# Mixture of experts: bias rows weighed by POOL, gates of four groups in four column tiles, x scaled by POOL

**Trace summary.** How to read it: one execution, slowest core, us unless ns; L and a number is a source line. 1 busy time by engine, 2 the same in 40 slices (tenths; PEclk the granted TensorE clock), 3 DMA queues, 4 the chain that set the end, 5 groups by cost and what they waited for, 6 DMA issues and landing times.

```text
span 396.2 us, 9523 instructions
## 1 busy us (share of the span) xinstructions
PE 339.0 (86%) x3350; PEld 247.7 (63%) x3354; DVE 264.1 (67%) x725; ACT 218.7 (55%) x440; POOL 126.4 (32%) x197
## 2 busy tenths in 40 slices
PE   2475789999979999999999999968999999738854
PEld 0353678787743777777667677746777776524632
DVE  6676669998646544752543525487788989468794
ACT  2234357777835755344434343325766677946884
POOL 8425052263550112011010010126656566512232
PEclk9989589999979999999999999989999999965699
DMA  6658885553180003810171100023445440000011
GB/s 192 161 157 194 205 221 139 172 139 121 32 262 5 0 2 71 171 25 2 40 210 30 33 6 0 0 67 104 121 136 152 127 125 5 2 0 7 25 32 45
DMA packets 51415, 35.05 MB, mean 88 GB/s; under 512 B 38360, under 2 KB 45872, under 8 KB 51376
## 3 DMA queue, kind: packets, MB, share of 16 engines
q1 hardware_dynamic: 42928, 31.83, 30.2%
q10 hardware_dynamic: 8448, 2.71, 2.9%
HBM read 24.60 MB, written 9.44 MB: 86 GB/s over the span
## 4 chain that ended last, share of the span: by engine, by line
PE 60%; DVE 23%; ACT 5%; DMA 4%; issue 4%; ACTq 2%; SPq 1%; DVEq 0%
PE ps_h L1550 15%; PE ps_ym L1560 14%; DVE negs L1105 9%; PE ps_vn L996 5%; PE ps_s L961 4%; PE ps_e L979 4%; DMA x_all<-in_x 3%; PE ps_oy L1031 2%; PE ps_s L957 2%; PE ps_oy L1021 1%; PE ps_tf L1952 1%; DMA q_rows<-q_dram 1%; DVE negs L1113 1%; PE ps_b L1577 1%; DVE gu L1813 1%
## 5 line engine op out<-in xcount | busy, mean ns | idle before, releaser
L1105 DVE TENSOR_REDUCE negs<-ps_s 128x8 f32<-128x1024 f32 x64 | 77.8, 1219 | 13.7 <-PE ps_s L961 12.8
L1177 ACT ACTIVATE probs<-ps_e 128x512 f32<-128x512 f32 x128 | 69.4, 594 | 16.3 <-PE ps_e L979 15.2
L1463 DVE SCALAR_TENSOR_TENSOR x_all<-ps_ym,c_g,x_all 128x128 f32 (+1 forms) x128 | 36.0, 345 | 63.2 <-PE ps_ym L1560 63.0
L1560 PEld LDWEIGHTS ps_ym<-w,hid 128*128 128x128 f32 x512 | 60.8, 192 | 9.2 <-issue 6.7
L1676 ACT ACTIVATE hid<-ps_h,b 128x512 f32<-128x512 f32 x64 | 43.2, 684 | 35.8 <-PE ps_h L1550 34.3
L1550 PE MATMUL ps_h<-tok_t,w 128*128 (+1 forms) x128 | 62.3, 610 | 0.0
L1560 PE MATMUL ps_ym<-w,hid 128*128 128x128 f32 x512 | 62.2, 276 | 0.0
L961 PE MATMUL ps_s<-k_rows,q_rows 96*128 96x128 bf16 x512 | 47.4, 229 | 4.1 <-DVE rest L713 1.9
L961 PEld LDWEIGHTS ps_s<-k_rows,q_rows 96*128 96x128 bf16 x512 | 37.8, 103 | 13.7 <-issue 5.0
L979 PE MATMUL ps_e<-q_rows,k_rows 128*128 128x128 bf16 x512 | 44.2, 225 | 0.4
L979 PEld LDWEIGHTS ps_e<-q_rows,k_rows 128*128 128x128 bf16 x512 | 35.1, 101 | 4.8 <-issue 1.5
(11 more groups left out here) (217 smaller groups left out, 551.7 us busy)
## 6 DMA issues: line engine op xcount, KB each, us to landing
k_rows<-k_dram SPq DMA_DIRECT2D x32, 288.0 KB
q_rows<-q_dram SPq DMA_DIRECT2D x32, 288.0 KB
k_dram<-parts SPq DMA_DIRECT2D x35, 128.0 KB, 2.6
q_dram<-parts SPq DMA_DIRECT2D x18, 128.0 KB, 2.2
w<-in_w SPq DMA_DIRECT2D x16, 128.0 KB, 2.7
ctx_t<-in_ctx_t SPq DMA_DIRECT2D x4, 256.0 KB, 6.9
out<-x_all SPq DMA_DIRECT2D x16, 64.0 KB, 1.5
x_all<-in_x ACTq DMA_DIRECT2D x1, 768.0 KB, 11.2
```

Of the source, the lines that this page charges most:

```text
L1105: dve.tensor_reduce(negs[:, b % 2, pair * PAIR:(pair + 1) * PAIR], ps_s[pair][:].rearrange("p n (h k) -> p (n h) k", h=HQ), AX_X, ALU.max, ...
L1177: act.activation(probs[:, s, q, :], ps_e[:, q % 2, :], ACT.Exp, scale=SCALE).then_inc(exp_done, 1)
L1463: dve.scalar_tensor_tensor(out=batch_of(x_all, g * G + j), in0=ps_y[:, e % 2, j * D:(j + 1) * D], scalar=c_g[:, j, e:e + 1], in1=batch_of( ...
L1560: last = pe.matmul(ps_y[:, e % 2, j * D:(j + 1) * D], hid[:, (e % 2) * M + m, j * P:(j + 1) * P], w2[:, e, m, :], start=(m == 0), stop=(m ...
```

**Timings so far.**

- time, median of 3 runs: 397.13 us (395.75 to 400.73)
- span of the profiled execution: 396.2 us
- PE (TensorE matmul) busy: 339.0 us (86%)
- DVE (VectorE) busy: 264.1 us (67%)
- ACT (ScalarE) busy: 218.7 us (55%)
- POOL (GpSimd) busy: 126.4 us (32%)
- 128 to 136 us: PE, DVE, ACT, POOL busy: 8.00, 5.53, 6.70, 1.16 us
- 164 to 192 us (28 us in the experts stage): PE, DVE, ACT, POOL busy: 28.00, 14.10, 12.01, 2.17 us
- L1463 (DVE adds an expert's output), idle before: 63.2 us, 63.0 of it until PE's `ps_ym`

**Reference program.**

```python
t = x * jax.lax.rsqrt(jnp.mean(x * x, axis=-1, keepdims=True) + RMS_EPS) * norm_weight
tokens = t.reshape(-1, D)
gate_logits = tokens @ gate_w.T                              # (2048, 8)
gate_scores, expert_idx = jax.lax.top_k(gate_logits, TOP_K)  # TOP_K = 2
routing_weights = jax.nn.softmax(gate_scores, axis=-1)
combine = jnp.zeros((T, E)).at[jnp.arange(T)[:, None], expert_idx].add(routing_weights)
def body(acc, params):
    W1, B1, W2, B2, c = params
    h = jax.nn.gelu(tokens @ W1.T + B1, approximate=False)   # 128 -> 256
    o = h @ W2.T + B2                                        # 256 -> 128
    return (acc + c[:, None] * o, None)
...
x = x + _L0_ffn_ref(_layernorm(x, axis=-1), ...)             # what is added to is x, and the part's input is its layernorm
```

**Modification.** The bias term is no longer made on TensorE. `b2` is loaded as one row of 8 x 128 values spread over all partitions, and POOL (`weigh_biases`) multiplies each expert's row by the expert's weight and sums over the 8 experts into the group's part of `tk`, 15 operations of 128x512 a group; VectorE adds the sum to `x_all` at expert 6 instead of 3. The gate weights are padded from 8 to 32 columns; the gate products of all four groups are issued together, each into its own 32 partitions of one bank, copied by one ScalarE instruction, and turned by four turnings of 128x128. The scaling and offset of x, 16 operations on VectorE, become 8 operations on POOL. Declarations of semaphores are left out of the diff below.

```diff
@@ -456,8 +456,8 @@
             "w1": sb("w1", [P, E, HID], F32), "w2": sb("w2", [P, E, M, D], F32), "ffn_w": sb("ffn_w", [P, 3, F], F32),
-            "gate_w": sb("gate_w", [P, E], F32), "norm_w": sb("norm_w", [P, 1], F32),
-            "b1": sb("b1", [P, E * M], F32), "b2": sb("b2", [E, D], F32),
+            "gate_w": sb("gate_w", [P, VW], F32), "norm_w": sb("norm_w", [P, 1], F32),
+            "b1": sb("b1", [P, E * M], F32),
@@ -642,6 +644,7 @@
                 pool.memset(c["magic"][:, n:n + 1], value).then_inc(consts, 1)
             pool.memset(c["zero"][:], 0.0).then_inc(consts, 1)
+            pool.memset(c["gate_w"][:], 0.0).then_inc(c["gate_clear"], 1)
             pool.wait_ge(made, 4)
@@ -940,7 +943,9 @@
             if layer == 0:
-                for key in ("gate_w", "norm_w", "b1", "b2"):
+                sp.wait_ge(c["gate_clear"], 1)
+                sp.dma_start(c["gate_w"][:, 0:E], t["gate_w"]).then_inc(c["gate_in"], 16)
+                for key in ("norm_w", "b1"):
                     sp.dma_start(c[key][:], t[key]).then_inc(c["gate_in"], 16)
@@ -1327,10 +1332,11 @@
         mark, sel = sb("mark", [P, 2, B], F32), sb("sel", [P, 2, B, E], F32)
         diff, ex, den, wt = sb("diff", [P, B], F32), sb("ex", [P, B], F32), sb("den", [P, B], F32), sb("wt", [P, 2, B], F32)
-        lg_t = c["probs"][0:E, 0]
+        lg_t = c["probs"][:, 0, 0, :]
         comb = sb("comb", [P, B, E], F32)
         hid = sb("hid", [P, 2 * M, GT], F32)
-        c_g, c_t = sb("c_g", [P, G, E], F32), sb("c_t", [E, GT], F32)
+        c_g, b2_rows = sb("c_g", [P, G, E], F32), sb("b2_rows", [P, E, D], F32)
+        product = c["o_t"][:].rearrange("p s (j d) -> p (s j) d", d=D)
         ps_q = ph.enter_context(nc.psum_tensor("ps_q", [P, GT], F32))
@@ -1370,6 +1377,9 @@
         def on_gpsimd(pool):
+            def spread(tile, g):
+                return tile[:, g * G:(g + 1) * G].unsqueeze(2).to_broadcast([P, G, D])
             for b in range(B - 2, B + 2):
@@ -1377,13 +1387,46 @@
             pool.tensor_copy(rank[:], rank_i[:]).then_inc(rank_ready, 1)
             tokens.root(pool, NG - 1)
+            pool.wait_ge(tk_ready, B + 2)
             for g in range(NG):
+                x_g = x_all[:, g * G:(g + 1) * G, :]
+                pool.tensor_tensor(x_g, x_g, spread(tokens.x_scl, g), ALU.mult).then_inc(x_added, 1)
+                pool.wait_ge(x_added, 2 * g + 1)
+                pool.tensor_tensor(x_g, x_g, spread(tokens.x_off, g), ALU.add).then_inc(x_added, 1)
+            def leave_keys(g):
                 pool.wait_ge(k_copied, 2 * (g + 1))
                 pool.tensor_tensor(k_rest[g], k_full[:, g], k_parts[:, g, 0], ALU.subtract).then_inc(k_rest_ready, 1)
-            with pool.Fori(0, NG - 1) as g:
+            def weigh_biases(g, experts):
+                for e in experts:
+                    n = g * (2 * E - 1) + max(2 * e - 1, 0)
+                    weights = comb[:, g * G:(g + 1) * G, e].unsqueeze(2).to_broadcast([P, G, D])
+                    row = b2_rows[:, e, :].unsqueeze(1).to_broadcast([P, G, D])
+                    out = tk[:, g * G:(g + 1) * G, :]
+                    wait(pool, b_step, n)
+                    pool.tensor_tensor(out if e == 0 else product, row, weights, ALU.mult).then_inc(b_step, 1)
+                    if e > 0:
+                        pool.wait_ge(b_step, n + 1)
+                        pool.tensor_tensor(out, out, product, ALU.add).then_inc(b_step, 1)
+            leave_keys(0)
+            pool.wait_ge(c["b2_in"], 16)
+            pool.wait_ge(t_done, NG)
+            pool.wait_ge(comb_ready, 1)
+            weigh_biases(0, range(3))
+            for g in range(1, NG):
+                leave_keys(g)
+                weigh_biases(0, (3, 4) if g == 1 else (4 + g - 1,) if g < NG - 1 else (4 + g - 1, E - 1))
+            weigh_biases(1, range(E // 2))
+            for g in range(NG - 1):
                 queries.root(pool, g)
+                weigh_biases(g + 1, range(E // 2, E))
                 queries.leave(pool, g)
+                if g + 2 < NG:
+                    weigh_biases(g + 2, range(E // 2))
             yield
@@ -1395,16 +1438,12 @@
             tokens.normalise(dve, NG - 1)
             tokens.scales(dve)
-            dve.wait_ge(tk_ready, B + 2)
-            for b in range(B):
-                dve.tensor_scalar(x_all[:, b, :], x_all[:, b, :], tokens.x_scl[:, b:b + 1], tokens.x_off[:, b:b + 1],
-                                  ALU.mult, ALU.add).then_inc(x_added, 1)
             ch = Chain(dve, top_step, 0)
             dve.wait_ge(g_done, 1)
             dve.wait_ge(rank_ready, 2)
-            ch.step(dve.tensor_copy(logits[:].rearrange("p b e -> p (b e)"), ps_g[:, 0:B * E]))
+            ch.step(dve.tensor_copy(logits[:].rearrange("p (g j) e -> p g j e", g=NG),
+                                    ps_g[:].rearrange("p (j g c) -> p g j c", j=G, g=NG)[:, :, :, 0:E]))
             ch.settle()
@@ -1435,9 +1474,9 @@
                 ch.step(dve.tensor_tensor(sel[:, n], sel[:, n], wt[:, n, :].unsqueeze(2).to_broadcast([P, B, E]), ALU.mult))
             ch.settle()
-            ch.step(dve.tensor_tensor(comb[:], sel[:, 0], sel[:, 1], ALU.add))
-            ch.settle()
-            dve.wait_ge(x_added, B)
+            dve.tensor_tensor(comb[:], sel[:, 0], sel[:, 1], ALU.add).then_inc(comb_ready, 1)
+            dve.wait_ge(comb_ready, 1)
+            dve.wait_ge(x_added, 2 * NG)
@@ -1463,12 +1501,12 @@
                                                  scalar=c_g[:, j, e:e + 1], in1=batch_of(x_all, g * G + j),
                                                  op0=ALU.mult, op1=ALU.add).then_inc(y_read, 1)
-                    if e == 3:
-                        dve.wait_ge(b_done, g + 1)
+                    if e == E - 2:
+                        dve.wait_ge(b_step, (g + 1) * (2 * E - 1))
                         dve.wait_ge(y_read, (n + 1) * G)
                         x_g = x_all[:, bass.ds(g * G, G), :]
-                        dve.tensor_tensor(x_g, ps_b[:].rearrange("p (j d) -> p j d", j=G), x_g, ALU.add).then_inc(b_read, 1)
+                        dve.tensor_tensor(x_g, tk[:, bass.ds(g * G, G), :], x_g, ALU.add).then_inc(b_read, 1)
                         dve.wait_ge(b_read, g + 1)
@@ -1527,20 +1565,20 @@
                 last.then_inc(t_done, 1)
-            def gate(g):
-                pe.wait_ge(tok_ready, g + 1)
-                wait(pe, lg_ready, g - 1)
-                pe.matmul(ps_y[0:E, g % 2, :], gate_w[:], tok_t[:, g * GT:(g + 1) * GT], start=True, stop=True)\
-                  .then_inc(lg_done, 1)
-            def turn_logits(g):
-                pe.wait_ge(lg_ready, g + 1)
+            def gates():
+                pe.wait_ge(tok_ready, NG)
+                for g in range(NG):
+                    last = pe.matmul(ps_y[VW * g:VW * (g + 1), 0, :], gate_w[:], tok_t[:, g * GT:(g + 1) * GT],
+                                     start=True, stop=True)
+                last.then_inc(lg_done, 1)
+            def turn_logits():
+                pe.wait_ge(lg_ready, 1)
                 for j in range(G):
-                    b = g * G + j
-                    last = pe.transpose(ps_g[:, b * E:(b + 1) * E], lg_t[:, g, j * P:(j + 1) * P], ident[0:E, 0:E])
-                return last
+                    last = pe.transpose(ps_g[:, j * P:(j + 1) * P], lg_t[:, j * P:(j + 1) * P], ident[:])
+                last.then_inc(g_done, 1)
@@ -1552,6 +1590,8 @@
             def out(g, e):
                 n = g * E + e
+                if isinstance(g, int) and n == 0:
+                    pe.wait_ge(lg_ready, 1)
                 pe.wait_ge(h_ready, (n + 1) * M)
@@ -1562,41 +1602,20 @@
                 last.then_inc(y_done, 1)
-            def turn_weights(g):
-                pe.wait_ge(cg_ready, g + 1)
-                wait(pe, ct_ready, g)
-                for j in range(G):
-                    last = pe.transpose(ps_c[0:E, j * P:(j + 1) * P], c_g[:, j, :], ident[:])
-                last.then_inc(ct_done, 1)
-            def bias(g):
-                pe.wait_ge(ct_ready, g + 1)
-                wait(pe, b_read, g)
-                for j in range(G):
-                    last = pe.matmul(ps_b[:, j * D:(j + 1) * D], c_t[:, j * P:(j + 1) * P], b2[:],
-                                     start=True, stop=True)
-                last.then_inc(b_done, 1)
             pe.wait_ge(c["max_done"][0], 2 * B)
             pe.wait_ge(c["exp_done"][0], NQ * B)
             pe.wait_ge(c["ot_ready"][0], B)
             pe.wait_ge(c["x_ready"][0], B)
-            pe.wait_ge(c["gate_in"], 16 * 4)
+            pe.wait_ge(c["gate_in"], 16 * 3)
             turn_tokens(0)
             turn_tokens(1)
             pe.wait_ge(tok_ready, 1)
             pe.wait_ge(c["expert_in"][0], 16 * 4)
             hidden(0, 0)
-            gate(0)
-            gate(1)
             turn_tokens(2)
             turn_tokens(3)
-            gate(2)
-            gate(3)
-            for g in range(NG):
```

(42 more changed lines are left out.)

**Forecast.** TensorE was taken to bound the expert stage; 6.1 us off its four groups and 1.6 us off the gating path made 7.7 us saved, with POOL's added work hidden, giving 389.5 us, range 385.5 to 394.5.

**Effect.** New time over old: 1.028, so slower.

The changed kernel takes 409.53 us (median of 6 runs, 405.39 to 412.17), the kernel before 398.41 us (6 runs beside it). The ratio is 1.028, with a 95% interval of 1.023 to 1.034: slower, about 11 us. The profiled execution has a span of 406.3 us against 396.2 us. A few executions run in a slightly slower state, and the ratios here leave these out while the medians do not.

A forecast was written before the change was run, and what follows sets the result against it.

The forecast's parts named there:

- TensorE bounds the stage, and 1.52 us taken off each group comes off the end.: Expert stage, 126 to 254 us: each of four groups loses gate turnings (0.44 us) and bias products (1.08 us), 6.1 us altogether.
- The gates run side by side in about 1 us, and the gate path shortens by 1.6 us.: Gating path from 120.47 to 126.6 us: falls from 6.1 to about 4.5 us, with four column tiles side by side.
- POOL's work on x fits before the gates are ready.: Ahead of the gates: POOL's 8 added operations for x, about 1.04 us each, finish before the gates are ready.
- In group 0 VectorE waits 1 to 2 us for POOL's sums, and the two-deep buffers absorb it.: Group 0: POOL ends near 159.5 us; VectorE waits 1 to 2 us, which TensorE's two-deep output buffers should just absorb.
- A group of some 30 us holds 18 us of POOL work, so groups 1 to 3 hide it.: Groups 1 to 3: POOL's 15 weighing operations a group, about 1.04 us each, are hidden within the group's length.
- The strongest way to the other side: the clock falls in the gate path and late biases stall group 0.: Gate path and group 0: TensorE's clock halves while awaiting copies and late biases stall it, 8 to 15 us, ending 397 to 405.
- VectorE's own work for x: VectorE's 4.2 us for x lay beside TensorE's work, so taking it away was forecast to be worth nothing.

**Why the prediction was wrong.**

The prediction was 389.5 us with a range of 385.5 to 394.5; the kernel took 409.5 us. The main cause is that POOL's weighing of the biases, meant to hide beside TensorE's work, made many of VectorE's own SBUF operations beside it last about two to four times as long (a normalisation 1.23 us instead of 0.345), so that VectorE came late and TensorE, which bounds the experts stage, waited for it. The stage handles the tokens in four groups, 0 to 3. The steps of the prediction, one by one:

- *TensorE bounds the stage, and 1.52 us taken off each group comes off the end.* Right by itself. With POOL's weighing left out, a group takes 29.6 us instead of 31.3, which is 1.7 us less, and the kernel 391.9 us (ratio 0.986).
- *The gates run side by side in about 1 us, and the gate path shortens by 1.6 us.* Right: 1.11 us; from the end of the first hidden product (120.47 before, 119.80 after) to the next (126.61, 124.17) it takes 4.37 us instead of 6.14, that is 1.8 us less.
- *POOL's work on x fits before the gates are ready.* Missed, at little cost. It ran from 119.0 to 127.6 us, the logits of the gates were turned by 124.2, and beside it VectorE's choice of the two experts was stretched, one operation from 0.29 to 1.01 us. TensorE did not wait for this in the changed kernel; it waited 0.7 us where POOL was held until the queries are normalised.
- *In group 0 VectorE waits 1 to 2 us for POOL's sums, and the two-deep buffers absorb it.* Right as long as VectorE is not stretched: it waited 1.76 us, and with POOL's work kept clear of VectorE's, TensorE had no wait from it. In the changed kernel, where VectorE was stretched as well, it lengthened a wait of TensorE: with the sums neither awaited nor read that wait was 3.0 us instead of 4.6.
- *A group of some 30 us holds 18 us of POOL work, so groups 1 to 3 hide it.* This step failed, and it is the main cause of the result. It counted POOL's free time and took for granted that VectorE's instructions last as long beside POOL's as without them. They do not: beside the weighing one normalisation of 128x128 took 1.23 us instead of 0.345, a quantising operation of 128x512 1.35 us instead of 0.48. TensorE, which before had no wait from 126 to 256 us, waited 11.4 us for VectorE (6.8 us for the normalised queries in groups 1 to 3, 4.6 us for the outputs' buffers in group 1), and ran at half clock behind three of the four waits, where a hidden product took 3.3 us instead of 1.72. With POOL held until the queries are normalised, the kernel took 397.2 us; with it also kept off the splitting of the keys and the quantisation in group 1, 391.5 us, all the weighing included. POOL's own time was a little under-sized (60 operations of about 1.04 us, where they took 71.5 us, 1.19 each), but it did fit beside TensorE's.
- *The strongest way to the other side: the clock falls in the gate path and late biases stall group 0.* The size (397 to 405 us) came near, the cause was another. From 120 to 124 us TensorE was busy for 2.22 of 4 us and the granted clock stayed at 1.00; it fell in groups 1 to 3, behind waits of 2.7 to 4.6 us for the stretched VectorE. In group 0 the late biases stalled VectorE, not TensorE.

What the two engines contend for is described by the Trainium skill, SBUF — State Buffer, section "Who interferes with whom": VectorE and GpSimd share one pair of SBUF ports, and a VectorE instruction that runs in a two-port mode, or takes two SBUF inputs beside a GpSimd instruction that reads SBUF, contends for it. Of the two-port case it says that whoever issues first has the pair for the whole instruction and "the other **fully blocks** (not throttle)". The traces agree: the normalisations, casts and operations on two SBUF tensors are stretched to about the length of a POOL instruction, halving POOL's instructions brought a normalisation from 1.31 to 0.77 us, a POOL operation of 1.05 us took 1.55 us where VectorE had started its own on two SBUF tensors first, and VectorE's adding with one tensor in PSUM stays at 342 ns.

VectorE's own work for x, 4.2 us that was taken away from it, lay beside TensorE's and was forecast to be worth nothing; nothing in the runs contradicts that, but it was not timed alone.

**What to carry to other kernels.**

Before work is moved to an idle POOL, list VectorE's instructions that will run beside it. In this case scalings and casts from SBUF to SBUF and operations on two SBUF tensors were stretched; sums over an SBUF tensor (0.67 us) and operations with one tensor in PSUM (0.34 us) were not. Count each of the first kind as long as one POOL instruction, and ask whether anyone waits for them. Place POOL's work beside VectorE's instructions of the second kind or its idle time; here two places at which POOL waits turned a loss of 2.8% into a gain of 1.3% (0.3 to 2.3%). Where it can't be placed, shorter POOL instructions hurt less than long ones, though POOL took longer in all (85.0 us against 71.5) and its sums came later.

**What the runs showed that was not expected.**

- A POOL instruction is stretched too when VectorE has gone first: in group 1 of the changed kernel additions of 1.27 us took 1.60.
- A wait can cost TensorE more than half as much again behind it: waits of 2.7 us in groups 2 and 3 were each followed by a hidden product that took 1.6 us longer at a granted clock of 0.50. Behind the wait of 1.5 us in group 1, and behind waits of at most 1.8 us in groups 1 to 3 of a kernel in which POOL did the same operations and nobody read the sums, the clock stayed at 1.00.
- POOL's addition of two tiles takes 1.27 us, its addition of one tile to itself 1.09 and its product of two broadcast rows 1.05 us, all for 128x512.
